# LayerNorms 1 to 3 whitened on ScalarE, and three transposes moved from TensorE to the DMA queue

### Which function is being tuned?

```python
x0 = ln(x)
h  = (L_norm @ x0) @ Wc + bc
x1 = relu(ln(h) * g1 + be1) + x0                   # LayerNorm 1
q, k, v = x1 @ Wq, x1 @ Wk, x1 @ Wv                # 4 heads of 64, masked softmax
x2 = ln(x1 + attention(q, k, v) @ Wo + bo) * g2 + be2      # LayerNorm 2
y  = ln(x2 + gelu(x2 @ W1 + b1) @ W2 + b2) * g3 + be3      # LayerNorm 3
xn = x + y
t  = ln(xn)                                        # router and experts read t
probs = softmax(t @ router_w.T)                    # the best 2 of 8 experts per token
out = xn + t + sum over the 2 of weight * (gelu(t @ w1 + b1) @ w2 + b2)
```

### Which lines change?

- LayerNorms 1, 2 and 3: ScalarE writes (x - mean) / std in one pass per graph, with scale and shift per partition; VectorE multiplies by the gain and adds what follows, in wide passes.
- The shift of LayerNorm 2 is no longer added to x2: it goes into b1 (through W1) and into b2.
- bc is put into PSUM by matmuls of TensorE, as bo and b2 were before, and the statistics of LayerNorm 1 and its whitening read that PSUM.
- x1, x2 and t are split in rows into a high and a low fp16 part (ScalarE and VectorE), and a transposing DMA from SBUF to SBUF turns all 16 blocks of 128x128 at once, one DMA for each of the three per group. The logits are then three fp16 matmuls per chunk in place of one float32 matmul.
- The order of work in the turn of every engine is another, as is the assignment of PSUM banks. The expert stage is unchanged but for semaphores.

The diff, cut to these parts; the removed lines of TensorE's turn are cut to the transposes:

```diff
-        x1s = sb("x1s", [P, 2, KC, GT], F16)
+        x1r = sb("x1r", [P, 2, T, D], F16)
+        x1s = sb("x1s", [P, 2, T, KC, P], F16)
...
-        tT = sb("tT", [P, KC, GT])
+        tr = sb("tr", [P, 2, T, D], F16)
+        tT = sb("tT", [P, 2, T, KC, P], F16)
...
+            def turned(dst):
+
+                return dst[:, :, :, :, :].rearrange("p s j c n -> p (s j c) n")
+
+            def in_line(src):
+                return src[:, :, :, :].rearrange("p s j f -> p (s j f)")
...
+                if m2.active(NG):
+                    own_wait(sp, const_ready, (x1lo_ready, m2.n(1)))
+                    if m3.active(NG):
+                        own_wait(sp, const_ready, (v_done, m3.n(1)))
+                    sp.dma_start_transpose(turned(x1s), in_line(x1r)).then_inc(x1_turned, 16)
                 if m5.active(NG):
-                    at = piece_rows(m5)
-                    if m6.active(NG):
-                        sp.wait_ge(piece_lo, m6.n(1))
-                    expert_piece(m5, at)
+                    own_wait(sp, const_ready, (x2lo_ready, m5.n(1)))
+                    sp.dma_start_transpose(turned(x2s), in_line(x2r)).then_inc(x2_turned, 16)
+                if m7.active(NG):
+                    own_wait(sp, const_ready, (trlo_ready, m7.n(1)))
+                    sp.dma_start_transpose(turned(tT), in_line(tr)).then_inc(t_turned, 16)
...
+                    whiten(row_out[:, m7.par(), :, TC:ID], zb, shifts[:, 4], rstd[:, 4]).then_inc(t_ready, 1)
+                if m1.active(NG):
+                    act.wait_ge(refine_step[1], m1.n(0, 4, 4))
+                    whiten(hb, tiles(D0[:, :]), shifts[:, 1], rstd[:, 1]).then_inc(whitened[1], 1)
...
+                    act.activation(tr[:, 0], row_out[:, m7.par(), :, TC:ID], ACT.Copy).then_inc(trhi_ready, 1)
...
+                    whiten(yb, yb, shifts[:, 2], rstd[:, 2]).then_inc(whitened[2], 1)
...
+                    act.activation(x1r[:, 0], x1[:, m1.par()], ACT.Copy).then_inc(x1hi_ready, 1)
...
+                    whiten(zb, zb, shifts[:, 3], rstd[:, 3]).then_inc(whitened[3], 1)
...
-            def centre(k, dst, src, gain):
-
-                for j in range(T):
-                    last = dve.scalar_tensor_tensor(out=dst[:, j], in0=src[:, j], scalar=mv[:, k, j, 0:1],
-                                                    in1=rows[:, gain], op0=ALU.subtract, op1=ALU.mult)
-                return last
-
-            def rescale(k, dst, src, addend, part):
-
-                for j in range(part.start, part.stop):
-                    last = dve.scalar_tensor_tensor(out=dst[:, j], in0=src[:, j], scalar=rstd[:, k, j:j + 1],
-                                                    in1=addend(j), op0=ALU.mult, op1=ALU.add)
-                return last
-
...
+                    dve.wait_ge(whitened[1], m1.n(1))
+                    dve.tensor_tensor(hb[:, :, :], hb[:, :, :], row(G1, ALL), ALU.mult)
...
+                    dve.tensor_tensor(tr[:, 1], row_out[:, m7.par(), :, TC:ID], tr[:, 0], ALU.subtract).then_inc(trlo_ready, 1)
...
+                    dve.wait_ge(whitened[2], m4.n(1))
+                    dve.tensor_tensor(x2[:, m4.par(), HALVES[0]], yb[:, HALVES[0]], row(G2), ALU.mult).then_inc(x2_ready, 1)
...
+                    dve.tensor_tensor(hb[:, :, :], hb[:, :, :], row(BE1, ALL), ALU.add).then_inc(hb_normed, 1)
...
+                    dve.tensor_tensor(x1r[:, 1], x1[:, m1.par()], x1r[:, 0], ALU.subtract).then_inc(x1lo_ready, 1)
...
+                    dve.tensor_tensor(zb[:, :, :], zb[:, :, :], row(G3, ALL), ALU.mult).then_inc(scaled[3], 1)
...
+                    dve.tensor_tensor(zb[:, HALVES[0]], zb[:, HALVES[0]], x_res[:, HALVES[0]], ALU.add).then_inc(xn_ready, 1)
+                    dve.tensor_tensor(zb[:, HALVES[1]], zb[:, HALVES[1]], x_res[:, HALVES[1]], ALU.add).then_inc(xn_ready, 1)
...
+                    stats(m0, 1, tiles(D0[:, :]), ALL).then_inc(stats_step[1], 1)
...
+                if i == BIAS_2:
+
+                    link(dve.tensor_tensor(rows[:, r], rows[:, r], rows[:, BE2], ALU.add))
+                    link(dve.tensor_copy(be2_h[:, 0], f_be2[:, :]))
+                    dve.tensor_tensor(be2_h[:, 1], f_be2[:, :], be2_h[:, 0], ALU.subtract).then_inc(beta_ready, 1)
...
+            dve.scalar_tensor_tensor(out=f_b1[:, :], in0=D3[:, 512:512 + HC], scalar=1 / WS, in1=f_b1[:, :],
+                                     op0=ALU.mult, op1=ALU.add)
...
             def logits(bank):
                 for j in range(T):
-                    for c in range(KC):
-                        last = pe.matmul(bank[:, j * E:(j + 1) * E], tT[:, c, j * P:(j + 1) * P], w_r[:, c],
-                                         start=(c == 0), stop=(c == KC - 1))
+                    n = 0
+                    for a, b in PARTS:
+                        for c in range(KC):
+                            last = pe.matmul(bank[:, j * E:(j + 1) * E], t_v[:, b, c, j], w_rs[:, a, c],
+                                             start=(n == 0), stop=(n == len(PARTS) * KC - 1))
...
-                    transposed(x2[:, m5.par()], D0, HALVES[1]).then_inc(x2T_done, 1)
...
-                    transposed(row_out[:, m7.par(), :, TC:ID], D0, ALL).then_inc(tT_done, 1)
+                m0, m1, m2, m3, m5, m6, m7, m8 = (u.back(k) for k in (0, 1, 2, 3, 5, 6, 7, 8))
                 if m3.active(NG):
                     if m2.active(NG):
...
+                        pe.wait_ge(q_ready, m2.n(1))
+                    pe.wait_ge(pT_ready[1], m3.n(0, 2, 2))
+                    mix_values(m3, D2[:, 0:512], 1).then_inc(pv_done[1], 1)
                 if m2.active(NG):
...
+                    if m8.active(NG):
+                        pe.wait_ge(count_ready, m8.n(1))
+                    pe.wait_ge(k_ready, m2.n(1))
+                    scores(D1, 0).then_inc(sc_done[0], 1)
+                    if m3.active(NG):
+                        pe.wait_ge(oT_ready[1], m3.n(1))
+                    scores(D2, 1).then_inc(sc_done[1], 1)
+                if m6.active(NG):
+                    pe.wait_ge(hid_ready[1], m6.n(1))
+                    project(D3, hid, w_f2, HC, BIAS_2).then_inc(f2_done, 1)
                 if m3.active(NG):
+                    if m2.active(NG):
+                        pe.wait_ge(score_step[1], m2.n(0, 3, 1))
                     pe.wait_ge(oT_ready[1], m3.n(1))
...
+                    project(D2, oT, w_o, KC, BIAS_O).then_inc(wo_done, 1)
                 if m5.active(NG):
                     if m6.active(NG):
                         pe.wait_ge(zb_ready, m6.n(0, 2, 2))
...
-                    transposed(x1[:, m1.par()], D3, HALVES[0]).then_inc(x1T_done, 1)
...
-                    transposed(x1[:, m1.par()], D3, HALVES[1]).then_inc(x1T_done, 1)
...
+                    pe.wait_ge(x2_turned, m5.n(1, 16))
+                    split_cols(D3, w_f1, 0, x2_v).then_inc(f1_done[0], 1)
+                if m7.active(NG):
+                    pe.wait_ge(t_turned, m7.n(1, 16))
+                    logits(D1[:, 0:512]).then_inc(lg_done, 1)
+                if m5.active(NG):
+                    if m3.active(NG):
+                        pe.wait_ge(yb_ready, m3.n(0, 2, 2))
+                    split_cols(D2, w_f1, 2 * P, x2_v).then_inc(f1_done[1], 1)
                 if m0.active(NG):
...
                     pe.wait_ge(x0_ready, m0.n(1))
                     mix_graph(D0, x0[:, m0.par()]).then_inc(xp_done, 1)
                 if m2.active(NG):
...
+                    if m5.active(NG):
+                        pe.wait_ge(hid_ready[0], m5.n(1))
+                    split_rows(D3, w_qkv[:, 2], x1_v).then_inc(v_done, 1)
                     if m7.active(NG):
...
-                    transposed(x2[:, m4.par()], D0, HALVES[0]).then_inc(x2T_done, 1)
+                        pe.wait_ge(top_step, m7.n(0, 3, 1))
+                    pe.wait_ge(prob_ready[0], m2.n(1))
+                    turn_probs(D1, 0).then_inc(pT_done[0], 1)
+                if m0.active(NG):
+                    pe.wait_ge(xplo_ready, m0.n(1))
+                    split_rows(D0, w_c, xp_v, BIAS_C).then_inc(h_done, 1)
                 if m2.active(NG):
...
+                    pe.wait_ge(pT_ready[0], m2.n(0, 2, 2))
+                    mix_values(m2, D1[:, 0:512], 0)
                     pe.wait_ge(prob_ready[1], m2.n(1))
                     turn_probs(D3, 1).then_inc(pT_done[1], 1)
+                if m7.active(NG):
+                    pe.wait_ge(picked_ready, m7.n(1))
+                    ranks(D1[:, 512:1024]).then_inc(rank_done, 1)
                 if m1.active(NG):
...
+                    if m5.active(NG):
+                        pe.wait_ge(hid_ready[1], m5.n(1))
+                    pe.wait_ge(x1_turned, m1.n(1, 16))
+                    split_cols(D2, w_qkv[:, 0], 0, x1_v).then_inc(q_done, 1)
+                    if m2.active(NG):
+                        pe.wait_ge(pT_ready[1], m2.n(0, 2, 2))
+                    split_cols(D3, w_qkv[:, 1], 0, x1_v).then_inc(k_done, 1)
 
```

(119 more changed lines are left out.)

540 lines of the change are left out of this document (220 added, 320 removed).

### Where does the old version spend its time?

One profiled execution on the slowest core, in us unless ns is written; L12 is line 12 of the kernel. 1 busy time (PEld: TensorE's weight loads), 2 busy tenths in 40 slices (PEclk: granted clock), 3 DMA queues, 4 the chain that ended last, 5 costly groups with the idle time before them and its releaser, 6 DMA issues.

```text
span 1952.2 us, 46298 instructions
## 1 busy us (share of the span) xinstructions
PE 1823.1 (93%) x13636; PEld 1433.5 (73%) x13637; DVE 1678.3 (86%) x5393; ACT 1264.9 (65%) x3147; POOL 786.2 (40%) x665
## 2 busy tenths in 40 slices
PE   5689999999999999999999999999749999899996
PEld 3467777777777777777778777777537777787885
DVE  4677899999999999999999999888758888788886
ACT  1366666666667666676666766655438889766664
POOL 0011122333322433224333233334536666666765
PEclk9899999999999999999999999999869999999998
DMA  4000111122111121111211112112255555477784
GB/s 120 20 30 18 52 39 53 50 66 81 54 51 49 62 84 54 51 49 60 82 59 51 49 55 74 50 42 77 94 159 161 174 171 172 134 233 232 231 237 124
DMA packets 149801, 180.66 MB, mean 93 GB/s; under 512 B 21339, under 2 KB 132957, under 8 KB 149600
## 3 DMA queue, kind: packets, MB, share of 16 engines
q1 hardware_dynamic: 123616, 112.19, 21.3%
q0 software_dynamic: 26112, 67.55, 9.3%
HBM read 99.49 MB, written 84.38 MB: 94 GB/s over the span
## 4 chain that ended last, share of the span: by engine, by line
PE 87%; DVE 5%; issue 2%; ACT 2%; POOL 2%; DMA 1%; SPq 1%; DVEq 0%; POOLq 0%; ACTq 0%
PE D L1328 17%; PE D L1318 16%; PE D L1534 10%; PE D L1516 9%; PE D L1343 8%; PE D L1371 4%; PE D L1296 4%; PE D L1356 3%; PE D L1379 3%; PE D L1309 3%; PE D L1362 3%; PE D L1502 3%; PE D L1303 2%; PE D L1283 1%; POOL partial_sums L581 1%
## 5 line engine op out<-in xcount | busy, mean ns | idle before, releaser
L541 POOL TENSOR_TENSOR prob<-prob,rinv 128x1024 f32<-128x1024 f32 x64 | 124.9, 1951 | 727.1 <-DVE rinv L1112 531.9
L547 POOL DMA_INDIRECT choice_rows<-row_out,slot_now x256 | 254.2, 993 | 153.3 <-DVE row_out L1166 89.4
L603 ACT ACTIVATE prob<-prob,nmx 128x128 f32<-128x128 f32 x512 | 197.7, 391 | 84.7 <-DVE nmx L945 84.7
L1534 PE MATMUL D<-m_w,prob 128*128 x1728 | 222.3, 276 | 16.5 <-issue 13.2
L1318 PE MATMUL D<-w_f,hid 128*128 128x256 f32 x1024 | 226.2, 379 | 0.0
L1318 PEld LDWEIGHTS D<-w_f,hid 128*128 128x128 f32 x1024 | 194.9, 190 | 29.1
L1534 PEld LDWEIGHTS D<-m_w,prob 128*128 128x128 f16 x1728 | 157.0, 97 | 76.4 <-issue 48.9
L581 POOL DMA_INDIRECT partial_sums<-x,idx x144 | 163.8, 1138 | 99.9 <-DVE x L1251 60.5
L581 POOL DMA_INDIRECT out_dram<-x,idx x144 | 164.6, 1143 | 82.2 <-issue 43.1
L746 ACT ACTIVATE prob<-D,m_b 128x256 f16<-128x256 f32 x288 | 120.8, 470 | 90.1 <-PE D L1516 89.1
L1328 PE MATMUL D<-x2s,w_f 128*128 128x512 f16 x768 | 175.7, 379 | 0.0
(11 more groups left out here) (269 smaller groups left out, 4425.4 us busy)
## 6 DMA issues: line engine op xcount, KB each, us to landing
x_in<-in_x_dram SPq DMA_DIRECT2D x32, 512.0 KB, 5.6
x_res<-in_x_dram SPq DMA_DIRECT2D x32, 512.0 KB, 4.8
row_out<-choice_rows SPq DMA_DIRECT2D x36, 260.0 KB
row_out<-choice_rows SPq DMA_DIRECT2D x36, 258.0 KB
x<-choice_rows SPq DMA_DIRECT2D x18, 260.0 KB, 2.9
x<-choice_rows SPq DMA_DIRECT2D x18, 258.0 KB, 3.4
hb<-partial_sums SPq DMA_DIRECT2D x18, 256.0 KB
yb<-partial_sums SPq DMA_DIRECT2D x18, 256.0 KB
```

The costliest lines, as they stand in the source:

```text
L541: return pool.tensor_tensor(prob[:, jj], prob[:, jj], rinv[:, jj].unsqueeze(2).to_broadcast([P, 8, P]), ALU.mult)
L547: pool.indirect_dma_start(out=slots[k], in_=row_out[:, g.par(), j, FROM[k]:FROM[k] + WIDTH[k]], in_offset=None, out_offset=bass.IndirectOf ...
L603: last = act.activation(prob[:, jj, i], prob[:, jj, i], ACT.Exp, bias=nmx[:, jj, i:i + 1], scale=float(1 / np.sqrt(HD)), accum_out=rsum[:, ...
L1534: last = pe.matmul(D2[:, b.par() * 512 + j * D:b.par() * 512 + (j + 1) * D], hS[:, b.par(), p, c, j * P:(j + 1) * P], m_w[:, 1, a, ds(e * ...
```

### How fast was the old version?

| | before |
|---|---|
| median of the timed runs | 1960.58 us |
| profiled execution, its span | 1953.93 us, 1952.2 us |
| busy: TensorE | 1823.1 us, 93% |
| busy: VectorE | 1678.3 us, 86% |
| busy: ScalarE | 1264.9 us, 65% |
| busy: GpSimd | 786.2 us, 40% |
| mean DMA rate over the span | 94 GB/s |

### What was expected?

TensorE was taken to set the time and to stay the limit: at most 32 x 2.8 = 90 us gained, less some 14 us for waits, with the expert stage unchanged, giving 1884 us, range 1852 to 1990 us.

### What happened to the run time?

Faster: a run takes 3.6% less time than it did.

The kernel after takes 1887.09 us (median of 4, 1885.1 to 1889.58), the kernel before 1959.59 us: a ratio of 0.9638, 95% interval 0.9624 to 0.9652, 72.5 us less. That is less than the 72.5 us between the medians, because the profiled execution of the kernel before is the fastest of its runs (1953.93 us) and that of the kernel after the slowest (1889.58 us).

The account below looks back on a forecast made before the run.

Parts of the forecast that it names:

- The transposes taken off TensorE are worth 2.8 us a group: Pipeline over 32 groups: 24 transposes per group leave TensorE, busy together 3.3 us, about 2.8 us of that real.
- The logits in fp16 cost a little less than in float32, and the bc matmuls give about as much back: TensorE per group: logits in two fp16 parts slightly cheaper, bc matmuls about cancelling that; TensorE estimated at 38.1 us.
- At most 32 times 2.8 us, 90 us, less some 14 us for waits in the tighter loop: Whole pipeline: TensorE stays the limit with less slack; at most 90 us gained, some 14 us taken off for waits.
- VectorE falls from 38.4 us to some 32 us per group: VectorE per group: loses four zb rescale passes at 0.877 us and twenty like passes, gets eight of four times the width.
- ScalarE rises to 34.6 us per group: ScalarE per group: twelve whitening passes of 0.589 us, 7.1 us, on top of 27.5 us; no longer far from the bound.
- The transposing DMA of x1 just fits: Between the use of x1 for v and next q, about 7 us; the 512 KB DMA was supposed to take 5.6 us.
- The way to the other side: A transposing DMA takes 11 us, TensorE waits 4 to 5 us per group, x load delayed too; kernel about 2030 us.

### Why was the prediction right in total, and where its steps were off?

The forecast was 1884 us, the measured time 1887.09 us. The main cause of the gain is the one that was argued: before, TensorE was busy for all of 300 us of the full pipeline and set the turn, and its work per group of four graphs fell from 40.91 us to 37.18 us, so a turn went from 40.91 us to 37.46 us; 24 full turns gave 82.8 us. One run shows that this work counts: with 24 transposes put back on TensorE as mere time, 2.65 us, a turn took 40.12 us and the kernel 1971.91 us, above the 1958.58 us of the kernel before. That the total came out within 4 us is in part luck, as it rests on terms that were off both ways. The gain was put at 90 us, and 85.5 us came (82.8 us in the full pipeline and 2.7 us in its filling); the loss was put at 14 us, and 21.0 us came (17.0 us in the emptying and 4.0 us in the expert stage). These sizes are from the profiled executions, which are 64.5 us apart; the medians are 72.5 us apart.

- *The transposes taken off TensorE are worth 2.8 us a group.* Right in size: 24 of them, put back, measured 2.65 us.
- *The logits in fp16 cost a little less than in float32, and the bc matmuls give about as much back.* This term was mis-sized. In the traces, the float32 logits of a group held TensorE for 1.8 us (702.79 to 704.60 us) and the 24 fp16 matmuls after hold it for 0.60 us (712.05 to 712.65 us); bc costs 0.43 us (720.52 to 720.95 us). That is 0.8 us net where nothing was expected. So TensorE works 37.2 us per group and not 38.1 us, and the turn fell by 3.45 us. These prices are read from the traces; no run put the logits or bc back.
- *At most 32 times 2.8 us, 90 us, less some 14 us for waits in the tighter loop.* Both factors and the place of the loss were wrong. Only 24 turns run with the pipeline full, each of them 3.45 us shorter; the filling gained 2.7 us. And the full pipeline hardly waits: TensorE idles 0.28 us a turn. The loss is in the emptying pipeline, from the last group's graph product to the first transpose of the expert stage, which got 17.0 us longer. Leaving the transposing DMAs out, in a single run, brought it down from 208.2 us to 196.5 us and left the turn at 37.46 us: 11.7 us of the loss is the price of handing over to those DMAs, which a full pipeline hides behind other groups and an emptying one does not. The prediction put no such term into its sum. TensorE's granted clock has a part in both: while the pipeline emptied, its mean was 0.90 before, 0.86 after and 0.88 without the DMAs, and the feed-forward's second layer took up to 8.37 us after in place of 7.07 us. By such rows an estimated 2 us of the 11.7 us and 2 us of the other 5.3 us come about that way, if longer matmuls delay the end one for one, which no run shows. The rest of the 5.3 us stays open. The expert stage, 4.0 us longer in this trace, took 511.3 to 514.7 us in the four profiled kernels that have it unchanged from the kernel after, so most of the 4.0 us can be chance.
- *VectorE falls from 38.4 us to some 32 us per group.* It fell to 36.3 us (290.94 of 300 us, times 37.46 us). About 3.8 us of that is waiting inside instructions: two small operations stand still while GpSimd multiplies or adds a whole tile (below). Had they not, the guess would have been near. Its count of the new passes was off: not eight of four times the width, but three of four times and four of twice the width came in, 6.3 us together.
- *ScalarE rises to 34.6 us per group.* It rose to 33.3 us (266.62 of 300 us, times 37.46 us). The twelve passes were priced at the mean duration of one, 0.589 us, but successive passes overlap: the three groups were busy 98.2 us in 16 turns (33.2, 33.0 and 32.0 us), 6.1 us a turn and not 7.1 us.
- *The transposing DMA of x1 just fits.* It did: v ended and q began 7.3 us apart (719.6 and 726.9 us in TensorE's timeline), the DMA lands in 4.3 us, and TensorE never waits for it in the full pipeline. The way to the other side that was named, a DMA of 11 us and a kernel of 2030 us, didn't come.

What the prediction left unsaid is that, in the new order of work, neither half stands alone. With the transposes on the DMA queue but LayerNorms 1 to 3 normalised by VectorE, VectorE was busy 295.92 us of 300, a turn took 40.46 us, and the kernel 1971.07 us. With the whitening on ScalarE but the time of the transposes on TensorE it took 1971.91 us. Both are 0.7% slower than the kernel before: the turn shortens by less than a microsecond, and the emptying, 22 to 28 us longer than before, takes it back (with TensorE's transposes the filling too, by 12 us). Both runs keep the transposing DMAs and the new order; the whitening moved by itself, in the old order, was not run.

What sets the turn now is, by the trace, a loop through two engines that is hardly longer than TensorE's own work. In order of time:

```profile
705.77 0.69 DVE L993 TENSOR_TENSOR zb<-D,x 128x512 f32<-128x512 f32 x1 [0.58 <-PE D L1349]
...
726.22 0.27 DVE L943 TENSOR_TENSOR picked<-oneh,sign 128x32 f16<-128x32 f32 x2
...
736.12 7.07 PE L1349 MATMUL D<-w_f,hid 128*128 128x256 f32 x32
...
743.23 0.69 DVE L993 TENSOR_TENSOR zb<-D,x 128x512 f32<-128x512 f32 x1 [0.59 <-PE D L1349]
```

VectorE waits for TensorE before its add of `zb` (705.77 us) and then works for 20.7 us without a wait that the profile shows, up to `picked` (726.49 us). TensorE waits 0.28 us for `picked`, starts the matmuls that rank the picked experts (726.55 us) and works without a wait for 16.6 us, up to the end of the feed-forward's second layer (743.19 us), for which the next add of `zb` waits (743.23 us). With the hand-overs that is the turn of 37.46 us; TensorE's work in it is 37.18 us. The run with the transposes put back does not tell the two apart by its direction, as they were put into TensorE's part of the loop, but its size speaks for the loop: 37.46 + 2.65 = 40.11 us against 40.12 us measured, where TensorE's work alone would give 39.83 us. So work taken off TensorE outside the stretch from 726.55 to 743.19 us should gain next to nothing now; that was not run.

### What carries over to other kernels?

When one engine is busy for the whole of a software pipeline's turn, the starts of its work in two successive turns give both the turn and the price of each piece, and taking pieces off pays one for one, but only as far as the next busiest engine, or a loop of waits through two engines, allows. Here moving work off one engine alone gained nothing, and off both 3.6%. Multiply the gain per turn by the full turns alone (24 of 32 groups here), and count the filling and the emptying by the latency of one group, where a hand-over to a DMA costs what the full pipeline hides (11.7 us here).

### What was not expected of the hardware?

Small VectorE operations became long where they met a tile-wide GpSimd operation. VectorE's timeline after:

```profile
714.13 1.86 DVE L1053 SCALAR_TENSOR_TENSOR shifts<-mv,rstd 128x4 f32<-128x4 f32 x1
...
721.12 2.44 DVE L937 TENSOR_TENSOR oneh<-eighth,topf 128x32 f32<-128x32 f32 x2
```

and GpSimd's at the same time:

```profile
713.74 2.23 POOL L560 TENSOR_TENSOR prob<-prob,rinv 128x1024 f32<-128x1024 f32 x1 [13.50 <-DVE rinv L1047]
...
721.14 2.37 POOL L578 TENSOR_TENSOR x_res<-x_res,rows 128x1024 f32<-128x1024 f32 x1
```

An operation of 4 elements per partition, 0.16 us elsewhere, takes 1.86 us and ends when GpSimd's does (715.99 and 715.97 us); the `oneh` pair, of which only the second started after GpSimd's operation, ends likewise (723.56 and 723.51 us). Before, the two `oneh` operations took 0.29 us together, and it was a rescale of `zb` that stood still. The subtraction for `xps`, which reads PSUM and SBUF, took its usual 1.22 us beside a GpSimd multiply (719.14 to 720.36 us). The Trainium skill (SBUF — State Buffer, section SBUF: two separate sides) describes a pair of SBUF ports that a VectorE operation with two SBUF inputs and a GpSimd operation that reads SBUF hold one at a time, the later one standing still; the trace agrees with it. Such a stall shows as busy time of VectorE, and not as a wait. Both stalls lie in VectorE's part of the loop that sets the turn, but without them TensorE's 37.18 us of work would still leave at most 0.28 us a turn to gain.

The transposing DMAs use more of the DMA engines than their bytes suggest. The queue's share rose from 21.3% of 1952.2 us to 36.4% of 1887.7 us, that is by 271 us of all 16 engines, 2.8 us for each of the 96; at the rate of the queue before (416 us for 112.19 MB) the same bytes would take 1.9 us. The packets rose from 149801 to 349754, about 2080 for each 512 KB, so about 250 bytes a packet. In the run without the three DMAs the queue's share is 22.2% of 1874.1 us, 416 us as before, so the 271 us are theirs.
